# Skip terms written into the y accumulators by ScalarE, in place of clears and adds

**Profiler page.** How to read it: one execution, slowest core, us unless ns; L and a number is a source line. 1 busy time by engine, 2 the same in 40 slices (tenths; PEclk the granted TensorE clock), 3 DMA queues, 4 the chain that set the end, 5 groups by cost and what they waited for, 6 DMA issues and landing times. The chain is left out here.

```text
span 724.1 us, 11626 instructions
## 1 busy us (share of the span) xinstructions
PE 586.1 (81%) x3097; PEld 400.7 (55%) x3098; DVE 494.4 (68%) x1235; ACT 348.0 (48%) x671; POOL 379.5 (52%) x465
## 2 busy tenths in 40 slices
PE   3058597879979997996998899799788999999910
PEld 1045474656647665674665666557455666666610
DVE  3747838777996896797699689675955344444447
ACT  3536564566456356655644745532511445554500
POOL 4615626631961673386087248336631366766744
PEclk9569679999999999999999999999989899999975
DMA  7200000000000000000000001300010122222156
GB/s 211 57 0 9 22 1 0 31 1 0 16 16 1 0 31 1 1 23 8 1 8 23 1 1 45 160 1 32 31 30 1 38 76 74 76 77 75 58 164 185
DMA packets 33646, 28.78 MB, mean 40 GB/s; under 512 B 7855, under 2 KB 30769, under 8 KB 33344
## 3 DMA queue, kind: packets, MB, share of 16 engines
q1 hardware_dynamic: 28992, 19.14, 9.2%
q0 software_dynamic: 4608, 9.07, 3.8%
HBM read 16.97 MB, written 11.75 MB: 40 GB/s over the span
## 5 line engine op out<-in xcount | busy, mean ns | idle before, releaser
L1702 POOL TENSOR_TENSOR seg<-adt,cst 128x512 f32<-128x512 f32 x64 | 73.8, 1158 | 94.1 <-PE bank L517 94.0
L459 PE MATMUL bank<-uT_hi,wc 128*128 128x512 f32 x256 | 88.4, 451 | 8.9 <-DVE w_in L959 5.7
L1809 POOL DMA_INDIRECT pairs<-zs,to_row x72 | 71.5, 994 | 28.4 <-issue 26.6
L1796 POOL DMA_INDIRECT slots<-xr,slot x64 | 65.5, 1023 | 17.4 <-issue 17.1
L751 PE MATMUL bank<-work,xnT 128*128 x144 | 73.7, 594 | 0.0
L1248 DVE TENSOR_TENSOR xqr<-magic,bank 128x256 f32<-128x256 f32 x72 | 30.3, 421 | 61.7 <-ACT magic L1598 60.7
L1492 ACT ACTIVATE bank<-bank 128x512 f32<-128x512 f32 x64 | 37.5, 586 | 72.0 <-PE bank L517 72.0
L517 PE MATMUL bank<-seg,cst 128*128 128x512 f32 x128 | 68.4, 617 | 0.0
L459 PEld LDWEIGHTS bank<-uT_hi,wc 128*128 128x128 f32 x256 | 49.4, 198 | 20.8 <-DVE w_in L959 6.3
L967 DVE TENSOR_TENSOR mm_<-bank,gm 128x512 f32<-128x512 f32 x64 | 43.9, 685 | 24.0 <-ACT bank L1492 24.0
L1598 ACT ACTIVATE magic<-bank 128x256 f32<-128x256 f32 x72 | 27.7, 384 | 56.6 <-PE bank L751 56.6
(11 more groups left out here) (237 smaller groups left out, 1503.9 us busy)
## 6 DMA issues: line engine op xcount, KB each, us to landing
xe<-slots SPq DMA_DIRECT2D x72, 66.0 KB, 1.8
x_all<-in_x SPq DMA_DIRECT2D x8, 256.0 KB, 5.5
work<-in_w SPq DMA_DIRECT2D x1, 2048.0 KB, 7.8
wc<-pairs SPq DMA_DIRECT2D x4, 512.0 KB, 5.5
out<-x_all SPq DMA_DIRECT2D x8, 256.0 KB, 2.6
pairs<-zs,to_row POOLq DMA_INDIRECT x72, 2.4
slots<-xr,slot POOLq DMA_INDIRECT x64, 2.3
work<-in_w SPq DMA_DIRECT2D x1, 1024.0 KB, 9.9
```

The lines of the kernel that those rows point to most:

```text
L459: mm = nc.tensor.matmul(ps[:], one, u[:, first + k:first + k + S], start=(part == 0 and k == 0), stop=(part == 2 and k == len(w) - 1))
L1702: g.tensor_tensor(seg[:, u % 2, :, :], adt[n % 2][:, c, d * HEADS:(d + 1) * HEADS].unsqueeze(2).to_broadcast([P, HEADS, P]), cst[:, (UPTO, ...
L1796: g.indirect_dma_start(slots_d, bass.IndirectOffsetOnAxis(ap=slot[:, k, j:j + 1], axis=0), xr[:, j, :], None).then_inc(scattered, 16)
L1809: g.indirect_dma_start(pairs_d, bass.IndirectOffsetOnAxis(ap=to_row[:, n, :], axis=0), ye[:, n, :], None, bounds_check=B * S * TOP - 1, oo ...
```

**Timings so far.**

| what | before |
|---|---|
| median of 3 runs (lowest to highest) | 730.89 us (729.0 to 733.84) |
| the profiled execution: its time, its span | 726.15 us, 724.1 us |
| PE busy, share of the span | 586.1 us, 81% |
| PEld busy (weight loads, overlap PE) | 400.7 us, 55% |
| DVE busy | 494.4 us, 68% |
| ACT busy | 348.0 us, 48% |
| POOL busy | 379.5 us, 52% |
| mean granted TensorE clock (share of full) | 0.928 |

**Reference program.**

```python
Y, final_state = ssd(xh * dt[..., None], A * dt, B, C, CHUNK)
y = Y + xh * D[:, None]
...
y = jnp.concatenate([jnp.zeros_like(y[:, :1]), y[:, :-1]], axis=1)
y_fw, y_bw = (y[:b], jnp.flip(y[b:], 1))
fd = x_og @ fc_D_w.T + D
y = y_fw + y_bw + x_og * jnp.repeat(fd, HEADDIM, axis=-1)
yg = y * silu(z)
yn = yg * jax.lax.rsqrt(jnp.mean(yg * yg, axis=-1, keepdims=True) + EPS) * norm_w
return yn @ out_proj_w.T
```

**Patch.** ScalarE copies a batch's skip terms into the two accumulator banks before the batch's first product (`mx_opened`), and all products of the batch accumulate on top of them. The clears of each batch are gone; one clear of each bank is left at the start of the program (`y_open`). VectorE's gate multiplies the accumulators by `zs` directly, without the add. On TensorE the first `mx_within` moves behind the three layer-0 gate products; on ScalarE the two copies stand between `l0_pre(l, 0)` and the squares of the batch before.

```diff
-            def mx_clear(n, ct):
-                pe.wait_ge(ya_r, 2 * n - 1 + ct)
-                nc.tensor.matmul(y_ps[ct][:], zero16[:, 0:P], zero16[:], start=True, stop=False, skip_group_check=True)
+            def y_open(ct):
+                nc.tensor.matmul(y_ps[ct][:], zero16[:, 0:P], zero16[:], start=True, stop=False,
+                                 skip_group_check=True).then_inc(y_mm0, 1)
...
                 lo, first, last = shifted(u)
+                if u == 0:
+                    pe.wait_ge(ya_r, 2 * n + 2)
                 pe.wait_ge(xdt_r, 4 * n + 4)
...
                 if l0:
                     l0_gates(l, 0)
-                if units:
-                    mx_clear(n, 0)
-                    mx_clear(n, 1)
-                    mx_within(n, 0)
                 if l0:
                     l0_gates(l, 1)
                     l0_gates(l, 2)
+                if units:
+                    mx_within(n, 0)
                 if conv:
                     mx_conv(c, 1, (lambda q: mx_squares(n - 1, q)) if gate else None)
...
+            pe.wait_ge(prep_p, 2)
+            y_open(0)
+            y_open(1)
             pe.wait_ge(ld_c, 16)
             layer0()
...
             def mx_gate(n):
                 q = n % 2
-                v.wait_ge(nbs_r, 2 * n + 2)
                 v.wait_ge(sh_mm, 6 * n + 6)
-                for ct in range(CT):
-                    v.tensor_tensor(skip[q][:, ct, :], skip[q][:, ct, :], y_ps[ct][:], ALU.add).then_inc(ya_r, 1)
                 v.wait_ge(pj_mm, n)
                 v.wait_ge(sq_r, 2 * n)
                 v.wait_ge(cv_r, 8 * n + 8)
                 for ct in range(CT):
-                    v.wait_ge(ya_r, 2 * n + ct + 1)
-                    v.tensor_tensor(yg[:, ct, :], skip[q][:, ct, :], zs[q][:, ct, :], ALU.mult).then_inc(yg_r, 1)
+                    v.tensor_tensor(yg[:, ct, :], y_ps[ct][:], zs[q][:, ct, :], ALU.mult).then_inc(yg_r, 1)
...
+            def mx_opened(n, ct):
+                s.wait_ge(nbs_r, 2 * n + ct + 1)
+                if n == 1:
+                    s.wait_ge(y_mm0, 2)
+                s.wait_ge(yg_r, 2 * n - 1 + ct)
+                act(y_ps[ct][:], skip[n % 2][:, ct, :], ACT.Copy).then_inc(ya_r, 1)
+
             def mx_squares(n, ct):
...
                 if l0:
                     l0_pre(l, 0)
+                if units:
+                    mx_opened(n, 0)
+                    mx_opened(n, 1)
                 if gate:
                     mx_squares(n - 1, 0)
                     mx_squares(n - 1, 1)
```

More of the change, by code:

```diff
@@ L271, in build @@
                              "ye_r"))
-        carried = sem("carried")
+        carried, y_mm0 = sem("carried"), sem("y_mm0")
         sum1, sum2, sum_p, spare_r = (sem(n) for n in ("sum1", "sum2", "sum_p", "spare_r"))
```

**Outcome.** The kernel now needs 0.87% more time.

The kernel with the change takes 735.45 us (median of 17 runs, 730.19 to 741.18) against 729.0 us for the kernel before on the same chip (17 runs, 723.42 to 733.84): a ratio of 1.0087, 95% interval 1.0059 to 1.0115. It is slower, by 6 us. The profiled execution took 737.58 us with a span of 735.6 us, at a mean granted TensorE clock of 0.900 of full speed; the profiled execution of before had 0.928. Over all timed runs the median of that clock is 0.905 with the change (16 runs) and 0.915 before (29 runs, beside the first four experiments). The two traces therefore lie further apart (11.5 us) than the two kernels do.

What follows compares the result with a forecast made beforehand. TensorE was taken to bound the middle of the kernel, waiting at batch boundaries for a chain over VectorE and ScalarE. Terms of +5.5 - 1.2 - 1.3 - 0.5 = +2.5 us led to 733 us, range 725 to 740.

Steps and rivals of the forecast that it cites:

- The time that VectorE saves waits: At the batch boundary: gate products ready by about 351, before ScalarE wants them, so the 1.29 us of adds gains nothing.
- TensorE's first sum of squares starts 1.1 us later: At five boundaries with layer-0 evictions: two ScalarE copies, about 1.23 us, stand ahead of the squares; +5.5 us.
- The two boundaries without layer 0: ScalarE is idle ahead of the squares there, so 0.6 us is gained at each; -1.2 us in the sum.
- the end of the last batch: The adds lie on the chain there, 1.28 us, and all of it is gained; -1.3 us in the sum.
- The first boundary: The first boundary between two batches, taken as -0.5 us.
- The forecast's sum: Over all boundaries and the end: +5.5 - 1.2 - 1.3 - 0.5 = +2.5 us.
- The clears: On TensorE at the boundary: 0.59 us taken away, counted as a gain in eight boundaries only if the delay is swallowed.
- The strongest other way: ScalarE's delay vanishes in later waits; freed adds and clears count in eight boundaries: up to 10 us faster; over 1% faster: 0.12.

Runs made afterwards that it cites:

- the first four experiments: The change with copies on VectorE (731.1 us), with clears put back (732.3), with the wait filled (728.46); the kernel before with two more ScalarE copies (737.42).

**Why the prediction was right, and where it was not.**

The prediction gave 733 us, 2 us more than before, within a range of 725 to 740; measured were 735.45 against 729.0 us. The side and the mechanism (two copies on ScalarE make TensorE late at five boundaries) were right; the sum lacked a term, and the move of 6.3 us is about three times the one forecast. That 733 lies so near 735.45 is partly luck: the lateness was taken too large, which made up for some of the missing term, and the forecast started from 730.89 us, 1.9 us above the median of 17 runs.

**The main cause.** At the five boundaries in which ScalarE evicts layer-0 gates, two copies stand ahead of the squares and of the eviction that TensorE waits for. Two such copies put alone into the kernel before, with clears and adds kept, made it 0.84% slower (737.42 us); the whole change makes it 0.87% slower. The delay is paid twice: once as a wait, and again because in some rounds the granted clock falls to 0.50 when TensorE works on behind it. When that wait was filled with four products of zeros and nothing else was altered, the change took 728.46 instead of 735.45 us, at the same lateness; the same products in the kernel before won nothing (731.69 us against 729.1) and did not raise its clock (0.914, and 0.915 without them).

Point by point:

- *The time that VectorE saves waits.* Right. With the change the gate product is ready before ScalarE starts its first eviction, and VectorE's multiplication by the decays waits for ScalarE 35.5 us in all, against 24.0 us before.
- *TensorE's first sum of squares starts 1.1 us later, at five boundaries, +5.5 us.* Right in kind, too large: it starts 0.85 us later at four boundaries and 0.66 us at one, 4.1 us in all. The pair of copies took 1.11 us, not 1.23, and the pair of squares 1.14 us, not 1.23.
- *The two boundaries without layer 0 gain 0.6 us each, the end of the last batch 1.28 us.* Right. The time from the last shift product to the first sum of squares shrank by 1.0 us (4.16 to 3.15), by 0.45 us (5.66 to 5.21) and, at the end, by 1.27 us (3.31 to 2.04): 2.7 us for 2.5 forecast.
- *The first boundary gains 0.5 us.* Taken without a reason, and not seen. In the two traces round 1 grew from 62.2 to 63.9 us, and it holds more time at half clock (13.7 us, against 3.6).
- *The term that was missing.* The forecast's sum of +2.5 us adds durations as if TensorE's products kept theirs. With the measured sizes it is 4.1 - 2.7 = +1.4 us; the ratio says 6.3 us. The remaining 5 us are put down to the clock: its median over the timed runs is 0.905 against 0.915, and one fall of 6.8 us cost 3.2 us. That figure is a remainder and was not measured alone. As an estimate from the runs: 29 runs of the kernel before go from 734.1 us at a clock of 0.904 to 726.3 at 0.931, and a line through them gives 2.7 us for 0.01; one through the 16 runs with the change gives 4.6 us.
- *The clears.* The forecast's sum gave them no term, and its other way counted them as 0.59 us of work saved a batch. With them put back behind the first gate product the change took 732.3 us, 0.39% less; the intervals of the two ratios (1.0015 to 1.0082 and 1.0059 to 1.0115) overlap a little. So on an engine that waits anyway the saving won nothing that can be seen, and the missing work probably had a price. This would fit the delay alone costing as much as the whole change, which has 2.7 us of gains beside it.
- *The strongest other way: the delay is swallowed later in the round, 721 us.* It did not come. In the kernel before with two copies more on ScalarE, a round at full clock takes 62.3 us against 61.4 without them.

Moving the copies to VectorE took the lateness away (first sum of squares 5.10 us after the last shift product instead of 6.14) and 4.3 us of the time, to 731.1 us, but the clock stayed low, at 0.900, and the kernel did not become faster than before. The trace of the change has 44.4 us at the lower clock in rounds 2 to 6: 20.5 us behind the late sums, and 23.9 us beside another wait, of 2.9 us, that TensorE has late in each of these rounds for ScalarE's `zs`. With the copies on VectorE the falls behind the sums are gone, and those beside the wait for `zs` are still there in all five rounds (20.5 us); the trace of the kernel before has two of them (6.8 us). What remains open is why a wait of the same length is followed by a fall in one round and not in another, and how much of this belongs to the missing clears or to the new order of TensorE's products: no run separates that.

**What to carry to other kernels.**

Before work is moved to an engine because it is idle on average, look at the stretch in which the work would land: ScalarE was 48% busy over the span and had no gap at the boundary. Work taken from TensorE just ahead of a wait was no gain here, and a wait can cost more than its length where the products behind it run at the lower clock (0.85 us of delay, then 3.2 us behind it at one boundary); read the granted clock by stretch as well as the waits. And compare clocks over many runs before a difference between two single traces is believed: here the traces differ by 11.5 us, the kernels by 6.

**What the runs showed of the hardware.**

- The clock can fall while TensorE is fully busy: with the change it stood at 0.50 for 6.8 us with TensorE busy for all 6.8 us, behind a stretch of 6.1 us in which TensorE had stood idle once, for 1.0 us. With that idle time filled, no fall came there. The Trainium skill, "TensorE: Matmul & The Clock Gate", section "A second HAM failure mode: psum-queue depth-cycling", tells of a kernel whose TensorE idles briefly and often and whose clock then swings between its two levels; the traces agree, with rounds of 62.3 us at full clock beside rounds of 64.1 and 66.1 us in one execution of the kernel before with two more copies on ScalarE.
- Products that compute nothing can pay: the change took 728.46 us with 24 products of zeros, 735.45 us without. Where TensorE did not wait, they did not pay: 731.69 us against 729.1.
- VectorE's gate product of 128x512 with both operands in SBUF took 0.68 us in nine of 16 cases and 1.03 to 1.53 us in seven. These seven began while a GpSimd product was running and ended 0.54 to 0.56 us after it; five of the short ones began 0.13 us before a GpSimd product. At the boundary before batch 5 the first of the pair overlapped one for 0.82 us and took 1.37 us. The Trainium skill, "GPSIMD Engine Reference", section "Specifications", says that GpSimd and VectorE contend for SBUF where VectorE has two SBUF inputs; these durations agree with it. With one operand in PSUM the product took 0.680 to 0.692 us in all 16 cases, but none of them began while a GpSimd product was running, so the operand in PSUM is not shown to be the reason. The product did become shorter, but VectorE was not what the boundary waited for.
